# Gated cross-attention and expert layer on one core: attention rows and selection rounds written out in place of loops on the engines

## The chip, the cores and the metric

The kernel runs on one core of a Trainium2 chip. A core has five engines that run side by side, each with an instruction stream of its own: TensorE (matrix products; the profile calls its products PE and its weight loads PEld), VectorE (DVE), ScalarE (ACT), GpSimd (POOL) and SyncE (SP), which here only issues transfers. They wait for each other through semaphores. The metric is the device time of one execution in microseconds (us).

## The reference

Sixteen sequences of 256 tokens, 512 wide, pass through one layer. The first half is an attention, causal, with 16 heads, whose queries come from the normalised x and whose keys and values come from a context; its output is added to x through a gate. The second half is a layer of 8 experts in which each expert picks 1024 of the 4096 tokens.

```python
x = x + tanh(g_xattn[0]) * xattn(layernorm(x), ctx, ctx, wq, wk, wv, wo, biases)
# ffn of layernorm(x):
scores = softmax(xt @ Wr, axis=-1)            # 4096 tokens x 8 experts
G, idx = top_k(scores.T, k)                   # k = 1024 tokens for each expert
h = gelu(einsum('ekd,edh->ekh', xt[idx], W1) + b1)
X_e = einsum('ekh,ehd->ekd', h, W2) + b2
out = zeros.at[idx].add(G[..., None] * X_e)
x = x + tanh(g_ffn[0]) * out
```

Every product is in float32 precision, made of three products of high and low parts.

## The kernel before

The program has four phases, one after the other, with a barrier between them: the weights of the attention are turned and split (to about 22 us), attention (to 864 us), the selection of tokens (to about 915 us), and the experts (to the end).

**Attention** is a pipeline over the 16 batch rows. Its function `step(i, p, h)` is written once for each engine. Step i does, side by side, the projections of row i + 1 ("P"), the attention heads of row i ("A") and the output projection, second norm and router of row i - 1 ("U"). A step has 16 positions, one for each head. At each position VectorE masks the scores of a head (L499, `E<-bank,mask`, with the row's minimum into `least`), ScalarE takes the exponential (L417 and L418, `E<-E,least`), TensorE transposes it (L667), ScalarE copies it out (L473), and TensorE multiplies it with the values (L683 to L685). Between these, TensorE fills two banks of PSUM with the projections (L694, `filling`), and VectorE and ScalarE empty them. The order of all this is written by hand in the table `FILLS`. The last thing that VectorE does in a step is `V<-bank,bv` (L553), and the first of the next step is a masked score (L499).

The steps -1 to 2 are written out. Then comes, on every engine by itself, a loop whose body holds two steps, an odd and an even one, since the buffers alternate. TensorE and ScalarE run six turns of it (steps 3 to 14), VectorE, GpSimd and SyncE five (steps 3 to 12). The rest is written out again. The loop's end, its branch, has the line L289 on each engine. In the loop a wait's value depends on the turn, and so comes from a register.

**Selection** finds, for each expert, the 1024th largest score by 15 rounds of two bits each. A round: VectorE counts how many scores reach each of three candidates (L995, `seen<-sc,cands`, three instructions), TensorE adds the counts over the partitions (L1073), VectorE picks the digit (L1005, L1008) and makes the next candidates (L1011) and base (L1013). VectorE's loop (L991) holds five rounds a turn and runs three turns; TensorE's loop (L1071) holds one round and runs fifteen.

**Experts** are written out in full, without loops.

The lines that the prediction speaks of:

```python
first = STEADY[0]
turns = (STEADY[1] - ahead - first) // 2
with eng.Fori(0, turns) as j:
    for k in range(2):
        step(2 * j + (first + k), (first + k) % 2, j + (first + k) // 2)
```

Of the kernel before, what the change touches and what calls it, by code (L numbers as in the profile page):

```python
# [53 lines left out]
LAST = BATCH  # L54
STEADY = (3, BATCH - 1)


def stages(i):


    if not isinstance(i, int):
        return "PAU"
    return "P" * (i + 1 < BATCH) + "A" * (0 <= i < BATCH) + "U" * (i >= 1)
# [88 lines left out]
def attention_phase(nc, a, out, rows_dram, ident, scores, tanh_g, psum, sb_all, sem):  # L152
    ctx = ExitStack()
    with ctx:
# [96 lines left out]
        def wait(eng, semaphore, value):  # L251

            if not isinstance(value, int) or value > 0:
                eng.wait_ge(semaphore, value)
# [10 lines left out]
        def wait_filled(eng, b, *whats):  # L265
            wait_banks(eng, filled, b, whats)

        def wait_drained(eng, b, *whats):
            wait_banks(eng, drained, b, whats)

        def qk_count(what, i):

            return len(BLOCKS) * (i + 1) - 2 + list(BLOCKS).index(what)

        def exists(b):
            return not isinstance(b, int) or b >= 0

        def at_start(i):
            return isinstance(i, int) and i == -1

        def steps(eng, step, ahead=0):

            for i in range(-1, STEADY[0]):
                step(i, i % 2, i // 2)
            first = STEADY[0]
            turns = (STEADY[1] - ahead - first) // 2
            with eng.Fori(0, turns) as j:  # L289
                for k in range(2):  # L290
                    step(2 * j + (first + k), (first + k) % 2, j + (first + k) // 2)
            for i in range(first + 2 * turns, LAST + 1):
                step(i, i % 2, i // 2)

        stored = [(x1_stored[p], 16 * (BATCH // 2)) for p in range(2)] + \
# [3 lines left out]
        @block.sync  # L299
        def _(sp):  # L300
            def stack(half, to, parts, order, split):

                fbs = slice(half * KB // 2, (half + 1) * KB // 2)
                for part_, ready in (("hi", qk_hi), ("lo", qk_lo)):
                    sp.wait_ge(ready, split)
                    sp.sem_inc(waited)
                    for n in (n for n, what in enumerate(order) if what == part_):
                        for j in range(HPB):  # L310
                            head = parts[part_][j * DH:(j + 1) * DH, fbs, :]
                            sp.dma_start(to[n * DH:(n + 1) * DH, j, fbs, :].bitcast(F32),
                                         head.bitcast(F32)).then_inc(stacked[half], 16)

            def step(i, p, h):

                if "A" in stages(i):
                    wait(sp, s_done, i * HEADS)
                    sp.sem_inc(waited)
                    stack(1, KS, KT, STACK[1], qk_count("K1", i - 1) + 1)  # L320
                    stack(1, QS, QT, STACK[0], qk_count("Q3", i) + 1)

                if not isinstance(i, int) or i + 2 < BATCH:
                    wait(sp, xn_ready, TPB * (i + 1))
                    sp.sem_inc(waited)
                    sp.dma_start(xin[p][:], x_v[i + 2]).then_inc(x_in[p], 16)
                    if exists(i):
                        wait_filled(sp, i, "CT1")
                        sp.sem_inc(waited)
                    sp.dma_start(cin[p][:], c_v[i + 2]).then_inc(c_in[p], 16)  # L330

                if "A" in stages(i):
                    if exists(i - 2):
                        sp.wait_ge(x1_stored[p], 16 * h)
                        sp.sem_inc(waited)
                    sp.dma_start(x1[p][:], x_v[i]).then_inc(xres_in[p], 16)

                if "P" in stages(i):
                    if "A" in stages(i):
                        sp.wait_ge(s_done, i * HEADS + HEADS // 2)  # L340
                        sp.sem_inc(waited)
                    stack(0, KS, KT, STACK[1], qk_count("K0", i) + 1)
                    stack(0, QS, QT, STACK[0], qk_count("Q0", i) + 1)
                if "U" in stages(i):
                    q = 1 - p
                    wait_drained(sp, i - 1, "O1")
                    sp.sem_inc(waited)
                    sp.dma_start(out_v[i - 1], x1[q][:]).then_inc(x1_stored[q], 16)
                    sp.wait_ge(prob_ready, i)
                    sp.sem_inc(waited)  # L350
                    sp.dma_start(rows_v[i - 1], rows[q][:]).then_inc(rows_stored[q], 16)

            steps(sp, step, 1)

        @block.gpsimd
        def _(pool):
            def inverse_deviation(mv, ve, rstd, ready_mv, n_mv, s_ve, n_ve, s_rstd):

                pool.wait_ge(ready_mv, n_mv)
                pool.sem_inc(waited)  # L360
                pool.tensor_scalar(ve, mv[:, :, 1], EPS, None, ALU.add).then_inc(s_ve, 1)
                pool.wait_ge(s_ve, n_ve + 1)
                pool.tensor_tensor(rstd, ve, half[:, 0:ve.shape[1]], ALU.pow).then_inc(s_rstd, 1)
                pool.wait_ge(s_rstd, n_ve + 1)
                pool.sem_inc(waited)

            def norm1(b, p):

                inverse_deviation(mv1, ve1[:], rstd1[:], ln1_mv, TPB * (b + 1), ln1_ve, b, ln1_rstd)
                if not exists(b - 1):  # L370
                    return
                if exists(b - 1):
                    wait_filled(pool, b - 1, "XT1")
                pool.sem_inc(waited)
                for t in range(TPB):
                    pool.tensor_scalar(xn[:, t, :], xin[p][:, t, :], mv1[:, t, 0:1], rstd1[:, t:t + 1],
                                       ALU.subtract, ALU.mult).then_inc(xn_ready, 1)

            def norm2(b, p, h, t):

                inverse_deviation(mv2[:, t:t + 1, :], ve2[:, t:t + 1], rstd2[:, t:t + 1], ln2_mv,
                                  TPB * b + t + 1, ln2_ve, TPB * b + t, ln2_rstd)
                if isinstance(b, int) and b == BATCH - 1:
                    return
                if t == 0 and exists(b - 2):
                    pool.wait_ge(rows_stored[p], 16 * h)
                pool.sem_inc(waited)
                pool.tensor_scalar(rows[p][:, t, 0:D], x1[p][:, t, :], mv2[:, t, 0:1], rstd2[:, t:t + 1],
                                   ALU.subtract, ALU.mult).then_inc(xn2_ready, 1)

            def step(i, p, h):
                q = 1 - p
                hq = h if p else h - 1
                if at_start(i):
                    norm1(0, 0)
                    norm1(1, 1)
                if "U" in stages(i):
                    pool.wait_ge(xres_in[q], 16 * (hq + 1))
                    pool.tensor_tensor(x1[q][:], x1[q][:], bo[:, None, :].to_broadcast([P, TPB, D]),
                                       ALU.add).then_inc(xb_ready, 1)  # L400
                if "U" in stages(i):
                    for t in range(TPB):
                        norm2(i - 1, q, hq, t)
                if not isinstance(i, int) or 0 <= i < BATCH - 2:
                    norm1(i + 2, p)
                if "U" in stages(i):
                    pool.wait_ge(prob_ready, i)
                    pool.tensor_copy(scores[:, :, :, bass.ds(i - 1, 1)], prob[:, :, :, None]).then_inc(score_kept, 1)

            steps(pool, step, 1)  # L410

        @block.scalar
        def _(act):
# [53 lines left out]
            def step(i, p, h):  # L467
# [18 lines left out]
                if at_start(i):  # L486
                    exp_head(0, 0)

            steps(act, step)

        @block.vector
        def _(dve):
# [149 lines left out]
                    ln1(1, 1, 0)  # L642
                    masked_scores(0, 0)

            steps(dve, step, 1)

        @block.tensor
        def _(pe):
# [127 lines left out]
                if at_start(i):  # L776
                    scores_of(0, 0, 0)

            steps(pe, step)

        return stored

# [94 lines left out]
def selection_phase(nc, a, ident, scores, raw1, raw2, w1_in, w2_in, index, b1, numbers, stored, psum, sem):  # L877
# [12 lines left out]
    ROUNDS = BITS // RADIX_BITS  # L890
    UNROLL = 5
    part, iota, tile_no, lane = numbers
    with ctx:
# [84 lines left out]
        def _(dve):  # L978
# [9 lines left out]
            dve.wait_ge(step_done, 3 + 2 * DIGITS)  # L988


            with dve.Fori(1, ROUNDS + 1, UNROLL) as it:  # L991
                for k in range(UNROLL):
                    n = it + k
                    for j in range(DIGITS):
# [71 lines left out]
        def _(pe):  # L1066
# [1 line left out]
                ins = pe.transpose(psum[0][:, t * P:(t + 1) * P], scores[:, t].rearrange("p e c -> p (e c)"), ident[:])  # L1068
            ins.then_inc(sc_turned, 1)
            pe.wait_ge(made, 4)  # L1070
            with pe.Fori(1, ROUNDS + 1) as n:  # L1071
                pe.wait_ge(counted, n)
                pe.matmul(psum[1][:, 0:DIGITS], same[:], counts[:], start=True, stop=True).then_inc(summed, 1)  # L1073
            pe.wait_ge(b1_in, 16)
# [828 lines left out]
```

## Time and profile before

| | us |
|---|---|
| median of 3 runs | 2312.68 |
| lowest and highest | 2311.24, 2318.09 |
| the profiled execution | 2316.57 |
| its span | 2314.80 |
| TensorE busy (products) | 2178.1 |
| VectorE busy | 1415.2 |
| ScalarE busy | 1242.4 |
| GpSimd busy | 408.3 |

All times in the profile count from the start of the span. A row of "groups" gives busy time and the mean of one instruction; the granted clock of TensorE is a share of 2.4 GHz, so 0.50 is 1.2 GHz. Records of branches, register instructions and waits carry a q behind the engine's name (DVEq is VectorE's sequencer). They aren't counted as busy. A wait is put down to the releaser that came last by the profile; where the engine that is named had long been done, it was something else.

### The profile page before, as it was taken

The page shows a single profiled execution, that of the slowest core. Times are in us where ns is not written, and L with a number is a line of the kernel's source. Part 1 is how long each engine was busy: PE and PEld are TensorE (multiplying, and loading weights), DVE is VectorE, ACT ScalarE, POOL GpSimd, SP SyncE. Part 2 cuts the span into 40 slices and gives each one's busy share as a digit, 9 for nine tenths or more (in the row PEclk, how much of TensorE's full clock was granted, in tenths as well). Part 3 has the DMA queues.
Part 4 walks back from the last instruction along what each step waited for, and adds up shares of the span by engine and source line. Part 5 has one row for each costly group of instructions (what it writes and reads, how often), then busy time and mean ns, then how long its engine had stood idle before and what let it go on. Part 6 is the DMA issues. An engine that isn't in the chain of part 4 may idle for free. (4 is left out here: it accounts for less than half of the span.)

```text
span 2314.8 us, 38695 instructions
## 1 busy us (share of the span) xinstructions
PE 2178.1 (94%) x12247; PEld 1883.4 (81%) x12247; DVE 1415.2 (61%) x3437; ACT 1242.4 (54%) x2349; POOL 408.3 (18%) x375
## 2 busy tenths in 40 slices
PE   5999999999999970799999999999999999999997
PEld 5999999999999960688788888788788888888886
DVE  3455545555545537766766766767767757757654
ACT  3566655655556620555546556546546546546543
POOL 2122322222233120003002002012012002102102
PEclk8899999999999975899999999999999999999999
DMA  4345434344433311224335325324334334324314
GB/s 154 92 112 142 124 101 118 111 126 122 112 113 108 102 55 43 73 76 122 90 87 131 89 78 137 91 86 125 91 101 118 79 101 124 80 94 123 92 54 97
DMA packets 147696, 235.75 MB, mean 102 GB/s; under 512 B 21312, under 2 KB 54224, under 8 KB 147536
## 3 DMA queue, kind: packets, MB, share of 16 engines
q1 hardware_dynamic: 132880, 199.50, 29.4%
q0 software_dynamic: 14656, 34.37, 8.0%
q8 instruction: 69, 1.13, 0.2%
q14 instruction: 91, 0.75, 0.1%
HBM read 149.77 MB, written 33.69 MB: 79 GB/s over the span
## 5 line engine op out<-in xcount | busy, mean ns | idle before, releaser
L1779 PE MATMUL bank<-w_hi,h_hi 128*128 128x512 f32 x1024 | 401.6, 392 | 2.7 <-DVE w_lo L1550 2.6
L1779 PE MATMUL bank<-w_hi,h_lo 128*128 128x512 f32 x1024 | 398.7, 389 | 0.0
L1779 PE MATMUL bank<-w_lo,h_hi 128*128 128x512 f32 x1024 | 398.7, 389 | 0.0
L1769 PE MATMUL bank<-x_hi,w_hi 128*128 128x512 f32 x896 | 355.7, 397 | 10.3 <-DVE x_lo L1489 6.8
L1769 PE MATMUL bank<-x_hi,w_lo 128*128 128x512 f32 x896 | 350.2, 391 | 0.0
L1769 PE MATMUL bank<-x_lo,w_hi 128*128 128x512 f32 x896 | 350.0, 391 | 0.0
L499 DVE CUSTOM_DVE_ANT_0 E<-bank,mask 128x128 f32<-128x128 f32 (+1 forms) x512 | 162.6, 354 | 237.5 <-PE bank L658 235.1
L473 ACT ACTIVATE ET<-bank 128x384 f32<-128x384 f32 x256 | 124.3, 486 | 213.4 <-PE bank L667 213.2
L1779 PEld LDWEIGHTS bank<-w_hi,h_hi 128*128 128x128 f32 x1024 | 192.3, 188 | 44.2 <-DVE h_lo L1558 3.8
L1779 PEld LDWEIGHTS bank<-w_hi,h_lo 128*128 128x128 f32 x1024 | 192.2, 188 | 40.0
L1779 PEld LDWEIGHTS bank<-w_lo,h_hi 128*128 128x128 f32 x1024 | 192.4, 188 | 38.8
L1769 PEld LDWEIGHTS bank<-x_hi,w_hi 128*128 128x128 f32 x896 | 168.8, 188 | 52.9 <-DVE x_lo L1489 7.2
L1240 POOL DMA_INDIRECT out_x<-y,picks_out x64 | 113.5, 1773 | 538.4 <-DVE y L1590 506.9
L1769 PEld LDWEIGHTS bank<-x_hi,w_lo 128*128 128x128 f32 x896 | 168.8, 188 | 36.0
L1769 PEld LDWEIGHTS bank<-x_lo,w_hi 128*128 128x128 f32 x896 | 169.1, 189 | 33.6
L1550 DVE TENSOR_TENSOR w_lo<-w_raw,w_hi 128x512 fp32r<-128x512 f32 x256 | 175.5, 686 | 20.3 <-ACT w_hi L1316 20.0
L1316 ACT ACTIVATE w_hi<-w_raw 128x512 fp32r<-128x512 f32 x256 | 158.5, 619 | 13.6 <-DMA w_raw<-in_L_ffn_W 13.2
L1350 ACT ACTIVATE h_second<-h_second,b 128x512 f32<-128x512 f32 x128 | 92.6, 724 | 124.4 <-DVE h_second L1582 124.3
L667 PE MATMUL bank<-ident,E 128*128 128x128 f32 x768 | 134.1, 284 | 16.6 <-ACT E L418 16.4
L417 ACT ACTIVATE E<-E,least 128x128 f32<-128x128 f32 x256 | 102.2, 399 | 62.4 <-DVE least L499 58.3
L1327 ACT ACTIVATE h_hi<-h_second 128x512 fp32r<-128x512 f32 x128 | 80.8, 631 | 99.3 <-issue 73.9
L1558 DVE TENSOR_TENSOR h_lo<-h_second,h_hi 128x512 fp32r<-128x512 f32 x128 | 89.1, 696 | 72.3 <-ACT h_hi L1327 70.7
(232 smaller groups left out, 4664.6 us busy)
## 6 DMA issues: line engine op xcount, KB each, us to landing
w_raw<-in_L_ffn_W SPq DMA_DIRECT2D x256, 256.0 KB, 2.7
w_raw<-in_L_ffn_W SPq DMA_DIRECT2D x64, 512.0 KB, 5.0
K_stacked<-KT_hi SPq DMA_DIRECT2D x256, 64.0 KB, 2.3
Q_stacked<-QT_hi SPq DMA_DIRECT2D x256, 64.0 KB, 2.0
token_rows<-rows SPq DMA_DIRECT2D x16, 520.0 KB, 3.1
xin<-in_x SPq DMA_DIRECT2D x16, 512.0 KB, 3.8
cin<-in_ctx SPq DMA_DIRECT2D x16, 512.0 KB, 4.8
K_stacked<-KT_lo SPq DMA_DIRECT2D x128, 64.0 KB, 2.0
```

Of the source, the lines that this page charges most:

```text
L417: act.activation(E[e][:, 0:P], E[e][:, 0:P], ACT.Exp, bias=least[e][:, 0:1], scale=-1.0)
L473: act.activation(ET[n % 2][:], PT[n % 2][:, 0:3 * P], ACT.Copy).then_inc(et_done, 1)
L499: ins = dve.tensor_tensor_reduce(out=E[e][:, lo:hi], in0=S[e][:, lo:hi], in1=mask[:, (1 - t) * P:2 * P], scale=-SCALE, scalar=-MASKED, op0 ...
L667: ins = pe.transpose(PT[n % 2][:, k * P:(k + 1) * P], E[n % 2][:, k * P:(k + 1) * P], ident[:])
L1240: pool.indirect_dma_start(out=out_rows, out_offset=bass.IndirectOffsetOnAxis(ap=picks_out[th][:, t:t + 1], axis=0), in_=y[:, t, :], in_off ...
L1316: act.activation(w2_hi[s % RING][:], raw2[s % 2][:], ACT.Copy).then_inc(w2_hi_done, 1)
L1327: act.activation(h_hi[s % RING][:], src[:] if s < HB else src, ACT.Copy).then_inc(h_hi_done, 1)
L1350: act.activation(tile, tile, ACT.Gelu, bias=b1[:, bass.ds(e, 1), m]).then_inc(h_done, 1)
L1550: dve.tensor_tensor(w2_lo[s % RING][:], raw2[s % 2][:], w2_hi[s % RING][:].bitcast(F32), ALU.subtract).then_inc(w2_ready, 1)
L1558: dve.tensor_tensor(h_lo[s % RING][:], src, h_hi[s % RING][:].bitcast(F32), ALU.subtract).then_inc(h_ready, 1)
L1769: ins = pe.matmul(ACC[at][:, :], l[:, k, :], r[:, x, k, :], start=(at in OPEN and i == 0), stop=(i == 5), skip_group_check=True)
L1779: return pe.matmul((R, Q)[th][t][:, :], x[s % RING][:, cols], w[s % RING][:, :], start=(m == 0 and n == 0), stop=(m == HB - 1 and n == 2))
```

## The change

The two kinds of loops are written out. `steps` calls `step(i, ...)` for each i from -1 to 16 with plain numbers, on all five engines; the 15 selection rounds are plain Python loops on VectorE and TensorE. Values that came from registers are now constants. What is computed, its order on each engine, the buffers and the semaphores are the same. The instruction streams get longer: in the rows of the order, TensorE from 7755 to 10416, VectorE from 2481 to 3297, ScalarE from 1658 to 2283, GpSimd from 240 to 321, SyncE from 351 to 489.

```diff
-        def steps(eng, step, ahead=0):
-
-
-
-            for i in range(-1, STEADY[0]):
-                step(i, i % 2, i // 2)
-            first = STEADY[0]
-            turns = (STEADY[1] - ahead - first) // 2
-            with eng.Fori(0, turns) as j:
-                for k in range(2):
-                    step(2 * j + (first + k), (first + k) % 2, j + (first + k) // 2)
-            for i in range(first + 2 * turns, LAST + 1):
+        def steps(step):
+
+            for i in range(-1, LAST + 1):
                 step(i, i % 2, i // 2)
...
-            steps(sp, step, 1)
+            steps(step)
...
-            steps(pool, step, 1)
+            steps(step)
...
-            steps(act, step)
+            steps(step)
...
-            steps(dve, step, 1)
+            steps(step)
...
-            steps(pe, step)
+            steps(step)
...
-            with dve.Fori(1, ROUNDS + 1, UNROLL) as it:
+            for it in range(1, ROUNDS + 1, UNROLL):
                 for k in range(UNROLL):
                     n = it + k
...
-            with pe.Fori(1, ROUNDS + 1) as n:
+            for n in range(1, ROUNDS + 1):
                 pe.wait_ge(counted, n)
                 pe.matmul(psum[1][:, 0:DIGITS], same[:], counts[:], start=True, stop=True).then_inc(summed, 1)
```

On VectorE, where one turn of two steps ends, before (L289 is the loop's branch; `rows` and `V` end a step, `E,least` is the first masked score of the next):

```order
L592 RECIPROCAL rinv<-rtot 128x2 [waits r_tot]
L596 TENSOR_TENSOR prob<-rexp,rinv 128x16 [waits score_kept,r_inv]
L597 TENSOR_TENSOR rows<-rexp,rinv 128x2x8
L553 TENSOR_TENSOR V<-bank,bv 128x16x32 [waits filled1]
L289 REGISTER_ALU
L289 COMPARE_AND_BRANCH
L499 ISA E,least<-bank,mask 128x128 [waits s_done,t_done]
L499 ISA least 128x1
```

The same place on VectorE now, at the end of step 4 (lines are 9 lower in the new file):

```order
L583 RECIPROCAL rinv<-rtot 128x2 [waits r_tot]
L587 TENSOR_TENSOR prob<-rexp,rinv 128x16 [waits score_kept,r_inv]
L588 TENSOR_TENSOR rows<-rexp,rinv 128x2x8
L544 TENSOR_TENSOR V<-bank,bv 128x16x32 [waits filled1]
L490 ISA E,least<-bank,mask 128x128 [waits s_done,t_done]
L490 ISA least 128x1
L490 ISA E,least<-bank,mask 128x256
L490 ISA least 128x1
```

Only the register addition and the branch are gone; the instructions either side stand in the same order.

On VectorE, the last round of a turn of the selection, before (the names are those of one round, above):

```order
L1005 TENSOR_SCALAR enough,digit<-bank 128x3 [waits summed]
L1008 TENSOR_SCALAR more<-digit,unit 128x1 [waits digit_ready]
L1011 TENSOR_TENSOR cands<-base_steps,more 128x3 [waits prepared,more_ready]
L1013 TENSOR_TENSOR base<-base,more 128x1
L991 REGISTER_ALU [waits base_ready,cands_ready]
L991 COMPARE_AND_BRANCH
```

On VectorE, a round and the start of the next, now:

```order
L996 TENSOR_SCALAR enough,digit<-bank 128x3 [waits summed]
L999 TENSOR_SCALAR more<-digit,unit 128x1 [waits digit_ready]
L1002 TENSOR_TENSOR cands<-base_steps,more 128x3 [waits prepared,more_ready]
L1004 TENSOR_TENSOR base<-base,more 128x1
L986 TENSOR_SCALAR seen,counts<-sc,cands 128x256 [waits base_ready,cands_ready]
```

Where the branch stood, the next round's first count stands directly, and it waits for what the branch waited for.

## Rows read from the trace of the kernel before

**Rows 1.** The page: the span; TensorE's granted clock in 40 slices, tenths of full speed

```profile
span 2314.8 us, 38695 instructions
...
PEclk8899999999999975899999999999999999999999
```

**Rows 2.** Windows: length, busy us (instructions) of each engine, PEclk, DMA share, GB/s

```profile
200.00:248.00 48.00, 47.77 (x373) 45.42 (x372) 25.62 (x101) 29.93 (x71) 13.44 (x12) 1.00 0.44 122
...
296.00:344.00 48.00, 45.76 (x355) 43.41 (x355) 25.70 (x101) 29.20 (x70) 13.43 (x12) 1.00 0.42 121
...
680.00:728.00 48.00, 47.77 (x372) 45.37 (x370) 25.61 (x101) 29.70 (x70) 13.42 (x12) 1.00 0.44 119
```

**Rows 3.** Line L289, 290 to 703: min/median/max ns, first and last start

```profile
L289 PEldq COMPARE_BRANCH  x5: 207/208/234, 294.9 to 698.4; - x5
...
L289 ACTq COMPARE_BRANCH  x5: 45/45/45, 297.7 to 701.2; - x5
...
L289 DVEq COMPARE_BRANCH  x5: 60/68/72, 298.7 to 702.2; - x5
...
L289 DVEq FUSED_REGOPS  x4: 85/85/85, 301.6 to 602.9; - x4
```

**Rows 4.** Line L289, 700 to 800, ScalarE's branch

```profile
L289 ACTq COMPARE_BRANCH  x2: 40/42/45, 701.2 to 796.7; - x2
```

**Rows 5.** Timeline of VectorE at 298.8: start, length, engine, line, operation

```profile
298.82 0.68 DVE L553 TENSOR_TENSOR V<-bank,bv 128x512 f32<-128x512 f32 x1
...
301.91 0.29 DVE L499 CUSTOM_DVE_ANT_0 E<-bank,mask 128x128 f32<-128x128 f32 x1 [2.40 <-PE bank L658]
```

**Rows 6.** Timeline of VectorE at 702.3, after its loop

```profile
702.33 0.68 DVE L553 TENSOR_TENSOR V<-bank,bv 128x512 f32<-128x512 f32 x1
...
702.93 0.28 DVE L499 CUSTOM_DVE_ANT_0 E<-bank,mask 128x128 f32<-128x128 f32 x1
```

**Rows 7.** Queues (packets, MB, share): 299.2-301.6; 702.4-704.8; 201-295; 300-780

```profile
q14 instruction: 1, 0.01, 1.3%
...
q1 hardware_dynamic: 230, 0.48, 51.0%
...
q8 instruction: 6, 0.10, 0.4%
...
q14 instruction: 21, 0.17, 0.1%
```

**Rows 8.** Waits of 298 to 303.5: us, times, longest

```profile
ACT E L417 <- DVE least L499: 3.2, 1, 3.2
```

**Rows 9.** Waits of TensorE, 200 to 795

```profile
PE bank L667 <- ACT E L418: 10.0, 14, 2.2
```

**Rows 10.** Windows at half clock, columns as in rows 2

```profile
149.00:152.70 3.70, 3.70 (x16) 3.17 (x14) 0.00 (x0) 0.49 (x1) 0.00 (x0) 0.54 0.00 0
343.80:347.20 3.40, 3.40 (x12) 2.72 (x12) 0.00 (x0) 0.04 (x1) 0.00 (x0) 0.50 0.00 0
405.30:408.70 3.40, 3.40 (x19) 3.40 (x18) 1.96 (x8) 2.11 (x5) 0.00 (x0) 0.51 0.40 96
...
647.60:654.40 6.80, 6.80 (x27) 5.93 (x25) 2.40 (x14) 1.39 (x4) 0.85 (x2) 0.50 0.00 0
```

**Rows 11.** Timeline of VectorE, selection: over a back branch, then without one

```profile
878.00 0.15 DVE L1013 TENSOR_TENSOR base<-base,more 128x1 int32<-128x1 int32 x1
878.81 0.48 DVE L995 TENSOR_SCALAR_CACHE_REDUCE seen<-sc,cands 128x256 f32<-128x256 f32 x1 [0.65 <-DVE base L1013]
...
880.91 0.15 DVE L1013 TENSOR_TENSOR base<-base,more 128x1 int32<-128x1 int32 x1
881.18 0.48 DVE L995 TENSOR_SCALAR_CACHE_REDUCE seen<-sc,cands 128x256 f32<-128x256 f32 x1
```

**Rows 12.** Timeline of VectorE: first count of round 1; first instruction after round 15

```profile
866.40 0.48 DVE L995 TENSOR_SCALAR_CACHE_REDUCE seen<-sc,cands 128x256 f32<-128x256 f32 x1 [0.23 <-DVE sc L986]
...
903.21 0.48 DVE L1026 TENSOR_SCALAR_CACHE_REDUCE larger<-sc,base 128x256 f32<-128x256 f32 x1 [0.29 <-DVE base L1013]
```

## The prediction

> **What bounds the kernel now.** I read the page first, then the three places where an engine jumps back. The span is 2314.80 us, the execution took 2316.57 us, so 1.77 us lie around the span [rows 1]. PEclk, the clock that TensorE was granted, stands at 9 and 10 tenths over the attention slices, with a dip to 5 where attention hands over to the experts [rows 1]. The change touches the first 903 us only: the attention rows (batch rows 3 to 14, inside a loop of two rows a turn) and the 15 selection rounds. The expert phase behind them is written out already.
>
> In windows of 48 us, about the length of one batch row, TensorE is busy 47.77 us of 48 in 200 to 248 and again in 680 to 728, at full clock: there it is the bound and nothing waits for another engine [rows 2]. In 296 to 344 it is busy 45.76 only [rows 2]. So the question is what happens near 298.
>
> Every engine runs its own copy of the loop, and L289 is its end. ScalarE's branch runs from 297.7 to 701.2 in five steps, four turns of two rows: 403.5 us, 100.9 a turn [rows 3]. The next turn of the same two-row body goes from 701.2 to 796.7, 95.5 us, 47.75 a row [rows 4]. In that last turn ScalarE and TensorE still loop, and jumped back at 701.2 and 698.4, while VectorE, GpSimd and SyncE have left theirs (VectorE falls through its branch at 702.2; its last go-on record is at 602.9) [rows 3]. So looping on TensorE and ScalarE costs nothing one can see; what makes four turns longer sits in the other three.
>
> It is VectorE. At 298.82 it starts `V<-bank,bv`, and the first masked score of the next row starts at 301.91, 3.09 us later [rows 5]. At the exit of the loop the same two instructions start 702.33 and 702.93, 0.60 apart [rows 6]. The view puts the wait down to the score matmul, but the matmul had long been done, and the record of L289 that lies between (301.6, three us after the branch) shows that it is VectorE's sequencer that comes late [rows 3, 5]. Within 299.2 to 301.6 one packet of the instruction queue q14 moves; in the 2.4 us at the same place after the exit only the data queue q1 moves [rows 7]. I read this as: the top of VectorE's body is no longer at hand and is fetched before it can go on. The stall passes down the chain exp, transpose: ScalarE's E waits 3.2 us for `least` [rows 8], TensorE's L667 up to 2.2 us for E; over 200 to 795 this is TensorE's one listed wait, 10.0 us [rows 9]; four times 3.09 - 0.60 = 2.49 is also 10.0.
>
> That is half of the 21.5 us. The other half is the clock. After three of the gaps it is granted at one half (405.3, 504.2, 606.6: the whole stretch at 0.51 while PE is busy), and at the end of three of the four long rows again (343.8, then two stretches of 6.8 us, the last from 647.6): seven times 3.4 us at 1.2 in place of 2.4 GHz, first, second and last shown [rows 10]. At half speed 27.2 us do the work of 13.6, so up to 13.6 are lost; 21.5 - 10.0 = 11.5 is what the turns show. The windows without a gap, 200 to 248 and 680 to 728, hold none [rows 2].
>
> **The change part by part.**
>
> *Attention, VectorE.* Four back branches go, and the four stalls with them. In their place the code runs on as at 702.33. The order of work does not move (the rows of the order before and after hold the same instructions either side of the branch). Term: 403.5 - 4 x 95.5 = **21.5 us**, of which 10.0 are gaps and 11.5 the clock. Bounds: if all clock dips stayed, 10.0; if they go and the one that lies in row 1, already straight code, goes too, 23.2.
>
> *Attention, the other four engines.* TensorE's and ScalarE's back branches (60 to 240 ns) are covered, as the turn of 95.5 us shows, which is no longer than two straight rows. SyncE's and GpSimd's back branches go too; what these two do is loads and norms for rows ahead, with much time to spare, and nobody in TensorE's list waits for them [rows 9]. Register additions and moves in front of waits vanish on all engines; cover: VectorE is busy 25.6 of 48 us, so its sequencer is not the limit [rows 2]. I take 0 for all of this. If the cover were gone, they would have shown in 95.5.
>
> *Straight code has to be fetched.* TensorE fetches its instructions through q8. From 201 to 295, the first pass of the loop, q8 moves 6 packets; in 300 to 780 it moves none and q14 alone moves 21, as TensorE's body of two rows stays at hand [rows 7]. After the change TensorE fetches all the way, about 6 per 94 us, 31 more in the 480 us. What one costs: in the first pass, with the 6 packets, TensorE is busy 47.77 of 48, exactly as in 680 to 728 with none [rows 2]. I take 0. The upper bound is that each costs what VectorE's missing page costs, 2.49. The Trainium skill, Runtime: NRT & Kernel Launch, section Instruction fetch mechanics, says that the sequencer fetches the next block while it executes the current one and that crossing a block is mostly hidden. By that rule the term is 0 too, and the window of the first pass agrees.
>
> *Selection, VectorE.* 15 rounds, five to a turn: two back branches, one entry, one exit. Inside a turn the last instruction of a round and the first of the next start at 880.91 and 881.18, 0.27 apart; over the back branch 878.00 and 878.81, 0.81 apart [rows 11]. Twice 0.54 = 1.08. Here no fetch is in it; the body is short. The wait after a 0.15 us instruction without a branch is 0.27 - 0.15 = 0.12; at the entry the idle time is 0.23, at the exit 0.29 [rows 12]: 0.11 and 0.17. Sum **1.4 us**, all on the path, since TensorE, GpSimd and ScalarE wait for VectorE here. Bounds 1.0 and 1.6. TensorE's loop of 15 turns branches while VectorE counts; its matmul comes as soon as `counts` is there. 0.
>
> Sum: 21.5 + 1.4 = 22.9 us; 2316.57 - 22.9 = 2293.7. The profiled execution lies 3.9 above the median of the three (2312.68; lowest 2311.24, highest 2318.09). Two dips of the clock more or fewer would make such a difference, and most dips go; so I do not carry the whole 3.9 over, but take 0.7 off: **2293 us**.
>
> **The rivals.**
>
> *The dips stay.* The clock falls at row ends for a reason of its own, the sparse work there: one such dip, at 149.3, lies in straight code ahead of any gap, its stretch has the clock at 0.54 with TensorE busy throughout [rows 10]. Then only 10.0 + 1.4 go: 2305.2 from the profiled execution, 2301.3 from the median. Against it: the windows 200 to 248 and 680 to 728 hold a row end each, the same work, and no dip [rows 2]. One or two may stay, at 1.7 us each; that is inside my own range.
>
> *A branch costs only itself.* The Trainium skill, Advanced Engine Details and Errata, section Control Flow Timing, gives a compare-and-branch about 108 ns; by it the six branches of VectorE would be 0.65 us in all. Worked from rows: the 0.54 us of a selection branch is the price of a branch whose target is at hand; six of those are 3.2, and 2316.57 - 3.2 = 2313.4, no change. It would be so if the 2.49 us were a data wait that the straight code meets as well. Against it: the same two instructions start 0.60 us apart at 702.33, where all data come alike [rows 5, 6].
>
> *Fetching becomes the bound (slower).* TensorE's 31 additional packets each hold it up. It decides from 22.9 / 31 = 0.74 us each; at the 2.49 us of VectorE's stall it is + 77 - 23 = + 54, or 2371 us; at 1 us each 2316.57 + 31 - 22.9 = 2325. For it: straight code can never stay at hand, on VectorE neither, and SyncE's 64 KB transfers hold the DMA engines near full in places. Against it: the first pass, above.
>
> *More goes than I count.* Fewer dips before and after attention as well (PEclk stands at 5 to 8 tenths in the slices where attention ends [rows 1]) by another alignment: up to 6 us, 2287.
>
> **How the numbers follow.** Forecast 74%, with its own range 2289 to 2298. Dips stay, wholly or mostly, 12%. More goes, 7%. Branch costs only itself 3%. Fetching bound 4%, of which half at a price that leaves it slower. Range for 8 in 10: 2287 to 2302. Below 0.3% (6.9 us) this kernel's time cannot be told from no change. Faster: 74 + 12 + 7, with 1 of the fetching case, 94%; same 4%; slower 2%.
>
> **What would show it.** In the new trace no start of VectorE's first score in a row lies more than 0.7 us behind its `V<-bank,bv`. TensorE's wait for E falls from 10.0 us to under 1. Each batch row from 2 to 14 takes 47.7 to 47.9 us, save those with a dip (49.4). q8 moves about one packet per 16 us right through attention. The pitch of the selection rounds is the same 2.37 us fifteen times. The forecast is wrong if rows without stall keep a length over 48, if new idle times appear on TensorE without a data releaser, or if half-clock stretches come at the row ends in most rows.

## The result and the profile after

The kernel after takes 2297.94 us, the median of 6 runs (2290.72 to 2299.09), against 2316.38 us for the kernel before on the same chip (median of 6, 2311.24 to 2324.74). The medians are 18.4 us apart; the means of the six, 2317.6 and 2296.6, are 21.0 apart. The ratio, which takes all the runs, is 0.9909, 95% interval 0.9883 to 0.9935: 21 us faster, give or take 6. A second timing beside the experiments gave 0.9905 [0.9882, 0.9927]. The profiled executions are 2316.57 before and 2299.09 after, 17.5 us apart.

The page of the kernel after, with the span, the busy time of TensorE, its granted clock and the two queues of instructions:

```profile
span 2297.3 us, 37284 instructions
...
PE 2166.5 (94%) x12247; PEld 1872.6 (82%) x12247; DVE 1414.1 (62%) x3437; ACT 1242.4 (54%) x2349; POOL 409.8 (18%) x375
...
PEclk9899999999999955999999999999999999999999
...
q8 instruction: 99, 1.62, 0.3%
q14 instruction: 93, 0.76, 0.1%
```

The matrix products are the same 12247; TensorE's busy time fell by 11.6 us all the same, since products at half clock last longer and fewer now run at half clock. 1411 recorded instructions are gone, those of registers and branches.

VectorE at the end of step 4, where the loop jumped back (the pair of [rows 5]), and TensorE's waits for 200 to 795 (the row of [rows 9]):

```profile
298.90 0.68 DVE L544 TENSOR_TENSOR V<-bank,bv 128x512 f32<-128x512 f32 x1
299.50 0.28 DVE L490 CUSTOM_DVE_ANT_0 E<-bank,mask 128x128 f32<-128x128 f32 x1
```

```profile
PE bank L658 <- ACT E L409: 3.9, 16, 0.8
```

The two starts are 0.60 us apart, not 3.09, and the longest wait of TensorE is 0.8 us, not 2.2. Windows of the kernel after, columns as in [rows 2]:

```profile
200.00:248.00 48.00, 47.84 (x372) 45.40 (x371) 25.58 (x101) 29.86 (x71) 13.40 (x12) 1.00 0.44 122
248.00:296.00 48.00, 47.84 (x372) 45.40 (x372) 25.57 (x101) 29.86 (x71) 13.40 (x12) 1.00 0.45 122
296.00:344.00 48.00, 47.84 (x372) 45.42 (x372) 25.57 (x101) 29.80 (x71) 13.38 (x12) 1.00 0.44 122
```

All three look alike now; 296 to 344 had 45.76 us of work on TensorE before.

**Where the 17.5 us are.** Three markers that are the same instruction in both kernels, each as its line, with first and last start: the router's probabilities at the end of each step (L597 before, L588 after, in 240 to 790), the turning of the scores ahead of the selection (L1068, L1059), and the first products of the experts (L1769, L1760). First the kernel before:

```profile
L597 DVE TENSOR_TENSOR rows<-rexp,rinv x11: 165/168/169, 251.0 to 750.0; 128x16 f32<-128x16 f32 x11
...
L1068 PE MATMUL bank<-ident,scores x2: 421/433/445, 865.1 to 865.3; 128*128 128x128 f32 x2
...
L1769 PE MATMUL bank<-x_hi,w_hi x896: 387/389/796, 937.0 to 2249.2; 128*128 128x512 f32 x180
```

The kernel after:

```profile
L588 DVE TENSOR_TENSOR rows<-rexp,rinv x12: 165/166/169, 251.0 to 777.0; 128x16 f32<-128x16 f32 x12
...
L1059 PE MATMUL bank<-ident,scores x2: 421/434/448, 846.2 to 846.4; 128*128 128x128 f32 x2
...
L1760 PE MATMUL bank<-x_hi,w_hi x896: 387/389/793, 916.8 to 2231.4; 128*128 128x512 f32 x180
```

Both reach 251.0 alike. Ten rows take 499.0 us before; eleven take 526.0 after, 47.82 a row, so ten take 478.2: **20.8 us** saved. By the start of the selection 18.9 are left (865.1 - 846.2): the end of attention gave 1.9 back. Selection: 18.9 becomes 20.2, **1.3** saved. The experts, whose code is the same, take 1312.2 from first to last before and 1314.6 after: 2.4 given back.

The 1.9 us are the clock once more. The stretch of half clock at the end of attention, before and after:

```profile
828.50:849.00 20.50, 18.15 (x80) 16.99 (x79) 4.79 (x20) 6.18 (x15) 4.54 (x3) 0.50 0.07 27
```

```profile
807.80:831.70 23.90, 21.55 (x91) 19.80 (x90) 5.07 (x23) 6.51 (x15) 4.73 (x4) 0.50 0.06 23
```

It is 3.4 us longer in this execution; half of that is 1.7. The 2.4 us in the experts are no effect of the change either: in the other kernels below, whose expert code is the same too, the same stretch took between 1312.9 and 1315.3 us, looped or not. The profiled execution of before is the lowest there. In the whole time, that of after was the slowest of its six, 2.5 us above their mean, and that of before lay 1.1 below its own: that is why the means are 21 us apart and the two profiles 17.5.

### The profile page after: what moved, and what is told of

It reads as the page before. It is cut to its first block and busy times, and to the rows that moved or that the text cites. A ratio compares the mean times of both kernels' runs of the same rounds, so it can differ in the third digit from the quotient of the medians.

```text
span 2297.3 us, 37284 instructions
## 1 busy us (share of the span) xinstructions
PE 2166.5 (94%) x12247; PEld 1872.6 (82%) x12247; DVE 1414.1 (62%) x3437; ACT 1242.4 (54%) x2349; POOL 409.8 (18%) x375
## 5 line engine op out<-in xcount | busy, mean ns | idle before, releaser
L1760 PE MATMUL bank<-x_hi,w_hi 128*128 128x512 f32 x896 | 355.4, 397 | 11.0 <-DVE x_lo L1480 6.7
L1760 PE MATMUL bank<-x_hi,w_lo 128*128 128x512 f32 x896 | 350.2, 391 | 0.0
L1760 PE MATMUL bank<-x_lo,w_hi 128*128 128x512 f32 x896 | 349.9, 391 | 0.0
L1760 PEld LDWEIGHTS bank<-x_hi,w_hi 128*128 128x128 f32 x896 | 168.8, 188 | 53.8 <-DVE x_lo L1480 7.1
L1760 PEld LDWEIGHTS bank<-x_hi,w_lo 128*128 128x128 f32 x896 | 168.7, 188 | 36.0
L1760 PEld LDWEIGHTS bank<-x_lo,w_hi 128*128 128x128 f32 x896 | 168.9, 189 | 33.7
```

What stands on the lines that cost most here:

```text
L1760: ins = pe.matmul(ACC[at][:, :], l[:, k, :], r[:, x, k, :], start=(at in OPEN and i == 0), stop=(i == 5), skip_group_check=True)
```

## The experiments

All ratios are against the kernel before, timed on the same chip in the same job. A ratio takes all the runs; it lies up to 0.0014, or 3 us, from the quotient of the two medians.

| kernel | ratio [95%] | four long rows and those behind them |
|---|---|---|
| VectorE alone written out | 0.9902 [0.9885, 0.9918] | no stall |
| all but VectorE written out | 0.9999 [0.9981, 1.0017] | +24.1 us |
| loops, VectorE shifted by 64 | 0.9895 [0.9874, 0.9917] | no stall |
| the same, second timing | 0.9911 [0.9890, 0.9931] | no stall |
| loops, shifted by 128 | 1.0009 [0.9991, 1.0026] | +22.6 us |
| loops, shifted by 192 | 0.9934 [0.9909, 0.9960], 2 runs | no stall |
| VectorE's loop of four steps | 0.9926 [0.9898, 0.9954] | +2.6 us |
| after, stalls put back | 0.9961 [0.9939, 0.9983] | +13.7 us |
| after, stalls 0.2 us longer | 1.0020 [1.0004, 1.0036] | +27.1 us |
| after, two waits swapped | 0.9914 [0.9890, 0.9938] | no stall |
| shifted by 64, selection written out | 0.9920 [0.9895, 0.9946] | no stall |
| after, second timing | 0.9905 [0.9882, 0.9927] | no stall, +2.6 us |

The last column is worked out from the one profiled execution of each kernel, by the first and last start of one instruction, less 47.74 us a row where TensorE or ScalarE loops and 47.82 where they don't. For the kernel before it is 21.6.

**Which engine.** VectorE alone written out:

```diff
-            with eng.Fori(0, turns) as j:
-                for k in range(2):
-                    step(2 * j + (first + k), (first + k) % 2, j + (first + k) // 2)
+            if eng is nc.vector:
+                for j in range(turns):
+                    for k in range(2):
+                        step(2 * j + (first + k), (first + k) % 2, j + (first + k) // 2)
+            else:
+                with eng.Fori(0, turns) as j:
...
```

> The kernel before with the attention steps written out on VectorE alone; TensorE, ScalarE, GpSimd and SyncE keep their loops, the selection keeps its. Theory (VectorE's sequencer fetches the top of its body anew after each back branch): all of the attention's part of the gain is here, 20 to 22 us less than before, the idle 2.5 us behind V<-bank,bv is gone at all four places, rows take 47.75 us. Rival (the back branches of GpSimd and SyncE delay loads or norms, or it takes all engines together): no more than 5 us less, and gaps on TensorE near 301, 401, 500 and 603 remain.

Measured 2296.24 us, ratio 0.9902: the whole effect. In the other kernel the condition is turned round.

> The reverse: attention written out on TensorE, ScalarE, GpSimd and SyncE, VectorE alone keeps its loop (and the selection its loops). Theory: time as before within 3 us (plus about 1 us for rows of 47.82 instead of 47.75), the four gaps of 2.0 to 2.2 us on TensorE stand where they stood, with half-clock stretches behind them. Rival: 15 to 21 us faster.

Measured 2318.36 us, ratio 0.9999: nothing. Its loop line on VectorE, branch and first instruction of a turn:

```profile
L294 DVEq COMPARE_BRANCH  x5: 60/68/72, 300.6 to 707.3; - x5
...
L294 DVEq FUSED_REGOPS  x5: 85/85/85, 205.0 to 607.8; - x5
```

Four turns take 406.7 us, where eight undisturbed rows take 382.6. It is VectorE's loop and no other; taking the back branches and the register work off the other four engines gains nothing.

**Why VectorE.** Two ways of taking the stall away without writing anything out. First its place: 64 instructions that do nothing ahead of VectorE's first work, where it idles.

```diff
+        padded = sem("padded")
...
         @block.vector
         def _(dve):
+            for _pad in range(64):
+                dve.sem_inc(padded)
             for n, name in enumerate(names):
```

> The kernel before, all loops kept, with 64 semaphore increments ahead of VectorE's work on the weights, where it idles 7 us anyway. They only shift VectorE's later instructions by 64 places. VectorE's loop body holds 327 instructions. Theory of an alignment (the stall comes only if the body spans one block of instructions too many): the four stalls vanish and the time falls by 19 to 21 us with all loops in place. Rival (a body of this length never stays at hand, wherever it begins): the four stalls stay at 2.8 to 3.1 us, time as before within 3 us.

Measured 2291.16 us, ratio 0.9895, 24 us where 19 to 21 were expected (the second timing, below, gives 21). All loops are still there, and the stall is gone. VectorE at the loop's end, and the loop line of VectorE for the four turns:

```profile
296.95 0.68 DVE L553 TENSOR_TENSOR V<-bank,bv 128x512 f32<-128x512 f32 x1
297.55 0.28 DVE L499 CUSTOM_DVE_ANT_0 E<-bank,mask 128x128 f32<-128x128 f32 x1
```

```profile
L289 DVEq COMPARE_BRANCH  x5: 50/56/72, 296.9 to 678.9; - x5
```

The branch is taken at 296.9 and the next row begins 0.60 us behind `V`, as in straight code; the four turns take 382.0 us. The jump itself costs nothing here. So whether the sequencer stalls depends on where the body of 327 instructions begins. That it stalls for a fetch is seen in the instruction queue q14 between 303 and 700, first before, then with the shift by 64:

```profile
q14 instruction: 18, 0.15, 0.1%
```

```profile
q14 instruction: 2, 0.02, 0.0%
```

The other engines' loops are the same in both kernels, so the packets that are gone were VectorE's. With the stall there are four to five of them in a turn, about what a body of 327 instructions fills (128 to a packet, worked out below): VectorE fetched about its whole body anew each turn, with one packet moving while it stood still [rows 7]. Without the stall it fetched next to nothing.

> The kernel before, all loops kept, VectorE's later instructions shifted by 128 places (64 took the stalls away). Theory A (blocks of 128 instructions, the size of q14's 8 KB packets at 64 B each, and three of them at hand): a shift by 128 is no shift, the four stalls of 2.5 us are back, time within 3 us of before. Theory B (blocks of 256, two at hand: a body of 327 fits from any start but the last 70 places of a block): still fits, no stalls, 19 to 26 us faster.

Measured 2319.45 us, ratio 1.0009. The stall is back, and q14 moves 18 packets between 310 and 700; VectorE with a shift by 128:

```profile
300.97 0.68 DVE L553 TENSOR_TENSOR V<-bank,bv 128x512 f32<-128x512 f32 x1
304.15 0.29 DVE L499 CUSTOM_DVE_ANT_0 E<-bank,mask 128x128 f32<-128x128 f32 x1 [2.50 <-PE bank L658]
```

> The kernel before with VectorE's instructions shifted by 192 places. By the theory of blocks of 128 a shift by 192 is a shift by 64: no stall, rows of 47.75 us, 2289 to 2300 us. Rival (a longer period, or chance): stalls of 2.5 us as with 0 and 128.

No stall, and no packet of q14 between 310 and 700; the loop line of VectorE with a shift by 192 spans 381.9 us:

```profile
L289 DVEq COMPARE_BRANCH  x5: 50/56/72, 304.6 to 686.5; - x5
```

The two runs took 2302.36 and 2302.95, above the 2300 that was expected. So many idle instructions are no longer free: VectorE's first work begins at 19.4 against 9.2 with a shift by 64, and TensorE's first scores at 58.4, 4 us later than with shifts of 0, 64 and 128. The profiled execution also had a first stretch of 20.5 us of half clock at the end of attention against 10.2 with a shift by 64. Stall at 0 and 128, none at 64 and 192: these four starts fit a pattern that repeats every 128 instructions. The Trainium skill, Vector Engine (DVE) Microarchitecture Reference, section Instruction fetch and dispatch, gives an instruction 64 bytes; 128 of them are 8 KB, the size of q14's packets (93 packets, 0.76 MB). The Trainium skill, Runtime: NRT & Kernel Launch, section Instruction fetch mechanics, says that a taken branch to a target outside the window at hand forces a fetch, and the stall of 2.5 us with its one packet [rows 7] agrees; it gives the block as 16 KiB, 256 instructions, of which two are held. With two such blocks at hand a body of 327 stalls only from the last 70 starts of a block, so not from two starts 128 apart, and the shift by 128 would have had no stall, as theory B says. Here it has one. Together with the 8 KB packets the measurement decides for blocks of 128 instructions on VectorE. That three blocks are at hand for jumping back fits a body of 327, which covers three or four depending on its start; this count is argued, not shown.

The second way is fewer jumps: a body of four steps.

```diff
+            per = 4 if eng is nc.vector else 2
+            turns = 2 * turns // per
             with eng.Fori(0, turns) as j:
-                for k in range(2):
-                    step(2 * j + (first + k), (first + k) % 2, j + (first + k) // 2)
-            for i in range(first + 2 * turns, LAST + 1):
+                for k in range(per):
+                    step(per * j + (first + k), (first + k) % 2, (per // 2) * j + (first + k) // 2)
+            for i in range(first + per * turns, LAST + 1):
```

> The kernel before, VectorE's loop with four steps in a turn and two turns (steps 3 to 10), one back branch in place of four. Theory: one stall is left, near 392, of about 2.5 us plus its half-clock stretch, 5 us in all; time 15 to 17 us under before. Rival (what costs is the length of the straight stretch that is fetched, not the jump back): the time stays as before, as all but one step in four is then fetched anew.

Measured 2299.94 us, ratio 0.9926. One stall, where it was expected:

```profile
391.65 0.69 DVE L555 TENSOR_TENSOR V<-bank,bv 128x512 f32<-128x512 f32 x1
394.82 0.29 DVE L501 CUSTOM_DVE_ANT_0 E<-bank,mask 128x128 f32<-128x128 f32 x1 [2.48 <-PE bank L660]
```

It had no half clock behind it in the profiled execution, where the row took 50.23 us in place of 47.75, and so cost 2.5 us and not 5. That is the price of a stall by itself.

**Why a stall of 2.5 us costs 5.** The kernel after, with idle work on VectorE where the jumps were:

```diff
+        idle_work = sb("idle_work", [P, 16], BF16)
...
+                if i in (4, 6, 8, 10):
+                    for k in range(4):
+                        dve.tensor_reduce(idle_work[:, 2 * (i - 4) + k:2 * (i - 4) + k + 1], bo[:], AX, ALU.max)
```

> The kernel after, with about 2.4 us of idle work on VectorE (four reductions of 512 elements into an unused tile) at the end of steps 4, 6, 8 and 10, where the back branches were. Theory (a VectorE late by 2.5 us at the row's start costs TensorE 2.2 us and then the clock): about 10 us of gaps and 3 to 7 half-clock stretches, 15 to 22 us slower than after, so near the time before. Rival (the clock's falls in the kernel before came from something else than the gaps): 8 to 11 us slower than after, no half-clock stretch behind the gaps.

Measured 2308.63 us, ratio 0.9961: over the kernel after, which was timed in other jobs, 11 us by the medians and 12 to 13 by the ratios. The profiled execution had 13.7 us of longer rows: four gaps of 1.83 us on TensorE and three half-clock stretches of 3.4 us, one right behind the second gap (404.6) and two at the ends of the third and fourth long row (544.5 and 643.5). This lay between the two theories, so the stall was made longer by 0.2 us (560 elements in place of 512, read from another tile, `w_hi`, since `bo` is not long enough).

> As the kernel with stalls put back, with 0.2 us more at each of the four places (reductions of 560 elements in place of 512), so that TensorE's gaps are 2.0 us as in the kernel before, not 1.83. There the gaps of 1.83 us left 3 half-clock stretches of the 7 and 13.7 of the 21.6 us. Theory (how often the clock falls hangs on how long TensorE pauses): gaps 2.0 us, 5 to 8 half-clock stretches, the four long rows and those behind them 18 to 22 us longer in all. Rival (chance of where the gap falls): 2 to 4 stretches and 12 to 15 us, as with 1.83.

Measured 2318.98 us, ratio 1.0020: slower than the kernel before. The gaps are 2.02 us now, and behind each gap one stretch of 3.4 us and one of 6.8 us at half clock. First gap, its first stretch, then the long stretches of the first and the last:

```profile
295.80:297.90 2.10, 0.15 (x1) 0.15 (x2) 1.06 (x5) 1.00 (x3) 0.00 (x0) 1.00 0.50 124
299.70:303.10 3.40, 3.40 (x19) 3.40 (x18) 1.77 (x6) 1.94 (x5) 0.00 (x0) 0.50 0.32 79
340.60:347.40 6.80, 6.80 (x26) 5.92 (x25) 2.33 (x14) 1.40 (x4) 0.86 (x2) 0.50 0.00 0
...
647.80:654.60 6.80, 6.80 (x26) 5.83 (x25) 2.19 (x12) 1.40 (x4) 0.72 (x2) 0.50 0.00 0
```

And the marker of the step's end, for ten rows, 505.3 us in place of 478.2:

```profile
L589 DVE TENSOR_TENSOR rows<-rexp,rinv x11: 166/166/172, 245.2 to 750.5; 128x16 f32<-128x16 f32 x11
```

Twelve times 3.4 us at half clock and 27.1 us, more than the theory had said (5 to 8, 18 to 22), and well past the rival. A pause of TensorE 0.2 us longer doubled what the four pauses cost in the profiled executions; the ratios, 0.9961 and 1.0020, are 14 us apart and agree. Over all kernels a stall cost 2.3 to 2.5 us with no half clock behind it, 3.6 to 4.2 with one stretch of 3.4 us, and 6.7 to 6.8 with three of them. The kernel before had two of the middle kind (4.0 and 4.2 us) and two of the dear one. What makes the same pause dear in one row and cheap in another was not settled.

**The 0.07 us a row.** Written-out rows take 47.82 us where looped ones take 47.75. In the trace of the kernel after, ScalarE's `qk` copy waits for two semaphores, TensorE's bank and VectorE's `qk_lo`. The bank comes last, and it stood in a waiting instruction of its own, with the copy 0.06 us behind; in the loop a register instruction had taken the early wait and the copy itself the late one.

```diff
                 if what in BLOCKS:
...
-                    wait(act, qk_lo, qk_count(what, i))
-                    act.wait_ge(filled[bank], n)
+                    act.wait_ge(filled[bank], n)
+                    wait(act, qk_lo, qk_count(what, i))
```

> The kernel after with ScalarE's two waits ahead of the qk copy in the other order, so that the late one (the bank filled by TensorE) is the one that the copy itself carries and the early one stands alone. Theory (the 0.06 us that rows lost against the loop's rows come from the late wait standing in an instruction of its own): rows take 47.75 us in place of 47.82, about 1 us in all, below what the timing can tell. Rival (straight code on TensorE or fetching costs it): rows stay at 47.82.

The marker of the step's end with the waits swapped:

```profile
L588 DVE TENSOR_TENSOR rows<-rexp,rinv x12: 166/168/169, 253.3 to 778.2; 128x16 f32<-128x16 f32 x12
```

524.9 us in eleven rows, 47.72 a row against 47.82: the theory holds, and the rows are even a little below the looped ones. In the timing it can't be seen: 2296.39 us, ratio 0.9914.

**The selection by itself.** Shift by 64, attention in its loops, selection written out.

> The kernel before with the attention loops kept and shifted by 64 on VectorE, and the selection rounds written out. Theory: attention as with the shift alone (rows of 47.75 us, no stall), the 15 rounds at one pitch of 2.375 us, 33.25 us from the first to the last instead of 34.26, entry and exit another 0.3 us shorter: 1.4 us under the shift alone, 20 to 25 us under before; the fastest of all by about 1 us, within noise of it. Rival (writing out the selection adds a fetch stall on VectorE of 2.5 us somewhere in its 250 instructions): a round of over 4 us.

Measured 2295.99 us, ratio 0.9920. TensorE's sums of the rounds:

```profile
L1076 PE MATMUL bank<-counts,same_expert x15: 164/185/188, 841.1 to 874.4; 128*128 128x3 bf16 x15
```

From first to last 33.3 us, a pitch of 2.38, as in the kernel after (848.8 to 882.0); no fetch stall. Its 1 us is far below what the timing can tell, and this kernel did not come out ahead of the shift alone.

**Side by side.** The kernel after and the shifted loops were timed once more on one chip.

> The kernel after once more, beside the loops shifted by 64, on one chip. Everything written out: 2290 to 2299 us, ratio to before 0.991. It should be within 0.3% of the shifted loops; by the rows of 47.82 against 47.75 it is 1 us slower, by the selection 1.4 us faster.

> The loops kept, VectorE shifted by 64, once more beside the kernel after. Theory (both have only lost the four stalls): within 0.3% of it, 2289 to 2300 us. Rival (writing out has a cost or a gain of its own elsewhere): over 5 us apart.

2297.64 and 2295.59 us, ratios 0.9905 and 0.9911: the same. 64 idle instructions gain what 816 additional ones on VectorE do. This time the profiled execution of the kernel after had a stretch of half clock in straight code without any gap ahead of it:

```profile
295.70:302.50 6.80, 6.80 (x28) 6.02 (x26) 2.75 (x15) 1.69 (x5) 1.39 (x2) 0.50 0.07 27
```

It cost 2.8 us in two rows (49.10 and 49.29 us). So such a dip can come by itself. More of the scatter between executions, 8 to 15 us in either kernel, may come from the end of attention. In the profiled executions of the three kernels shifted by 64, each the fastest of its own, the first stretch of half clock there is 10.2 us, and the last interval but one of the step's mark is 38.0 to 38.2 us; in the profiled kernel after they are 23.9 and 43.5. Why they differ is not shown.

## Why the prediction was right or wrong

*The bound and the stall* held. The back branch on VectorE, and on VectorE alone, was the cause; the first two experiments show it each way. The straight run at 702.33 was the right measure of what is left: 0.60 us. The one stall that was read, 3.09 us, stood for all four; the other three are 3.31, 3.16 and 3.05.

*Attention, 21.5 us.* The ten rows gave 20.8. The step that missed is the zero for register work on the four other engines. Removing it moved a late wait into an instruction of its own, for 0.07 us a row, 0.7 us in the ten rows. I had looked only at whether those engines were covered, not at which instruction carries which wait afterwards.

*10.0 us of gaps and 11.5 of clock.* The sum of 21.5 was right, as it is the measured length of the four long turns less straight rows, and the match of the two numbers 10.0 was partly luck: TensorE's four long gaps were about 8 us of the 10.0, and the other 2 are small waits that every row has, 3.9 us of them in the kernel after. The forecast that this wait would fall from 10.0 us to under 1 missed for the same reason. The price of a bare stall, 2.5 us, is shown by the loop of four steps.

*The clock goes with the stalls* held: none of the half-clock stretches behind the gaps came back in the profiled kernel after, and stalls made by hand brought back three of them, or twelve. The prediction counts seven; they are eight, as its own 27.2 us are eight times 3.4. The 1.7 us that I set for one that might remain is a little more than the dip without a gap cost in the second timing (2.8 us for two stretches).

*Fetching straight code, zero.* Held. q8 moves 30 packets in 300 to 780 (31 forecast; 30 more over the whole page), TensorE is busy 47.84 us of 48 while it does, and the 0.07 us a row is accounted for by the waits.

*Selection, 1.4 us.* 1.3.

*The total.* The profiled pair differs by 17.5 where the sum said 22.9. The 5.4 between them: 0.7 for the waits, 0.1 in the selection, 1.9 for a longer half clock at the end of attention, 2.4 of scatter in the experts, 0.3 behind their last first product. The time of 2293 lay 5 us below the median of 2297.94, which is the very edge of the forecast's own 2289 to 2298; the median of before had itself moved from 2312.68 (3 runs) to 2316.38 (6 runs). The gain of 22.9 us is close to the 21.0 of the means and 4.5 above the 18.4 of the medians.

*The rivals.* "The dips stay" and "a branch costs only itself" fell with the shift by 64, where the branches stay and the dips in the rows go, though one dip in straight code did come by itself in the second timing. "Fetching becomes the bound" would have shown as longer rows, and in the profiled kernel after all from row 2 to 13 take 47.79 to 47.83 us. "More goes" did not happen in the profiled kernel after, where the half clock at the end of attention was longer; it does vary between executions, as the ones shifted by 64 show.

## What to carry to other kernels

When a loop on an engine costs time, look at the first instruction after the jump on each engine: here one of five was late, by 2.5 us, and only because of where its body lay. Before code is written out, shift the loop by some 64 instructions and see whether the stall goes; that is a change of three lines, and it depends on every instruction ahead of it, so it can come back with the next edit. Writing out is longer, but without a jump back it does not hang on that.

A start of VectorE that was 2.5 us late, and paused a busy TensorE for 2 us, cost 2.5 us where the clock held, and up to 6.8 us where it fell.

## What the runs showed of the hardware

- A jump back on VectorE to a body of 327 instructions stalls its sequencer for 2.5 us at some starts and not at others (stall at shifts of 0 and 128, none at 64 and 192, as a period of 128 instructions gives). With the stall q14 moved 18 packets in four turns, without it 2 or none. Bodies of 260 recorded instructions on ScalarE and 864 on TensorE did not stall at the one start that each had.
- Four pauses of TensorE of 2.02 us cost 27.1 us, with twelve stretches of 3.4 us at 1.2 GHz; four of 1.83 us cost 13.7 us, with three such stretches (one profiled execution each).
- Of two waits ahead of an instruction, the order in the code decides which one it carries itself; where the late one stood alone the instruction came 0.06 us later.
